# A two-layer graph network: scan flags for 16 features, attributes added from PSUM, gathers written out

**Profiler page.** How to read it: one execution, slowest core, us unless ns; L and a number is a source line. 1 busy time by engine, 2 the same in 40 slices (tenths; PEclk the granted TensorE clock), 3 DMA queues, 4 the chain that set the end, 5 groups by cost and what they waited for, 6 DMA issues and landing times.

```text
span 1118.8 us, 22768 instructions
## 1 busy us (share of the span) xinstructions
PE 1008.4 (90%) x8580; PEld 991.6 (89%) x8580; DVE 955.6 (85%) x1297; ACT 846.3 (76%) x656; POOL 809.8 (72%) x861
## 2 busy tenths in 40 slices
PE   1999999999999999996579999999999999999940
PEld 1999999999999999996579999999999999999940
DVE  8899999998989898996848998989898988898742
ACT  4888898888887888885354888888887888788720
POOL 5777777777777777775647777777777777777745
PEclk9999999999999999998559999999999999999955
DMA  7153534443534343442222333333333333332222
GB/s 192 39 166 99 161 114 145 120 139 95 163 93 138 119 138 119 127 132 59 47 48 54 98 93 85 93 84 93 85 93 85 92 86 85 93 91 67 68 52 32
DMA packets 73286, 111.37 MB, mean 100 GB/s; under 512 B 29138, under 2 KB 62770, under 8 KB 73264
## 3 DMA queue, kind: packets, MB, share of 16 engines
q1 hardware_dynamic: 46512, 90.64, 23.4%
q0 software_dynamic: 26752, 20.45, 12.6%
HBM read 69.37 MB, written 41.65 MB: 99 GB/s over the span
## 4 chain that ended last, share of the span: by engine, by line
POOL 50%; issue 21%; PE 17%; ACT 5%; DVE 4%; DMA 2%; POOLq 0%; ACTq 0%; DVEq 0%
POOL attr L411 28%; POOL gat L411 18%; PE banks L1039 16%; POOL val L454 4%; ACT msg L538 2%; ACT gap L490 1%; ACT onehot L495 1%; DMA attr<-table_d,idx 1%; DVE banks L792 1%; DVE onehot L747 1%; DMA val<-scan_d,end_i 0%; ACT rows L592 0%; ACT rows L590 0%; DVE state L757 0%; ACT rowsel L594 0%
## 5 line engine op out<-in xcount | busy, mean ns | idle before, releaser
L1039 PE MATMUL banks<-parts,onehot 128*128 128x240 f32 x8320 | 966.7, 278 | 40.2 <-DVE onehot L747 22.5
L1039 PEld LDWEIGHTS banks<-parts,onehot 128*128 128x128 f32 x8320 | 953.0, 191 | 50.9 <-issue 19.3
L411 POOL DMA_INDIRECT gat<-table_d,idx x390 | 378.8, 971 | 129.8 <-issue 126.1
L411 POOL DMA_INDIRECT attr<-table_d,idx x390 | 368.2, 944 | 131.2 <-issue 117.6
L747 DVE TENSOR_SCALAR onehot<-keyraw,level 128x2052 fp32r<-128x2052 f16 x156 | 365.6, 2344 | 8.2 <-DVE attr L805 6.8
L529 ACT COPY rows<-state 128x1488 f32<-128x1488 f32 (+1 forms) x52 | 153.0, 2942 | 95.9 <-DVE state L757 63.0
L490 ACT ACTIVATE gap<-keyraw,below 128x2052 f16<-128x2052 f16 x104 | 208.6, 2006 | 3.4 <-issue 1.7
L792 DVE COPY_PREDICATED banks<-mine,banks 128x384 f32<-128x384 uint8 (+1 forms) x416 | 189.6, 456 | 25.2 <-PE banks L1039 12.2
L538 ACT ACTIVATE msg<-attr 128x1488 f32<-128x1488 f32 (+1 forms) x52 | 153.9, 2960 | 66.4 <-DMA attr<-table_d,idx 57.3
L495 ACT ACTIVATE onehot<-gap 128x2052 fp32r<-128x2052 f16 x104 | 199.5, 1918 | 1.7
L757 DVE TENSOR_TENSOR_SCAN state<-banks,msg 128x1536 f32<-128x1536 f32 x50 | 167.8, 3357 | 1.7
(11 more groups left out here) (145 smaller groups left out, 241.5 us busy)
## 6 DMA issues: line engine op xcount, KB each, us to landing
scan_d<-rows SPq DMA_DIRECT2D x50, 744.0 KB, 3.3
keyraw<-key_d SPq DMA_DIRECT2D x52, 513.0 KB
attr<-in_edge_attr_dram SPq DMA_DIRECT2D x24, 744.0 KB, 4.2
gat<-table_d,idx POOLq DMA_INDIRECT x390
attr<-table_d,idx POOLq DMA_INDIRECT x390, 2.4
scan_d<-rows SPq DMA_DIRECT2D x2, 600.0 KB, 3.3
val<-scan_d,end_i POOLq DMA_INDIRECT x50, 2.5
attr<-in_edge_attr_dram SPq DMA_DIRECT2D x1, 651.0 KB, 4.5
```

Source lines behind the costliest of these rows:

```text
L411: nc.gpsimd.indirect_dma_start(out=to[:, t, :], out_offset=None, in_=table_d[L].ap(), in_offset=bass.IndirectOffsetOnAxis(ap=idx[s][:, Q + ...
L1039: last_one = nc.tensor.matmul(ps_gat[j % 2][:, o, 0:Z * D], onehot[s][:, h, q * P:(q + 1) * P], parts[:, h, n, :], start=(h == 0 and o % 2 ...
```

**Starting point.**

| what | value |
|---|---|
| median of 3 runs | 1120.33 us (1118.2 to 1121.77) |
| the profiled execution, its span | 1121.2 us, 1118.8 us |
| busy: TensorE, VectorE, ScalarE, GpSimd | 1008.4, 955.6, 846.3, 809.8 us |
| gathers of layer 0: first start, last start | 22.7, 519.1 us |
| gathers of layer 1: first start, last start | 581.3, 1067.0 us |
| TensorE, second half of a chunk starts at (layer 0; 14 chunks apart) | 241.02, 511.24 us |
| chain that ended last, largest shares | GpSimd 50%, issue 21%, TensorE 17% |

**Reference program.**

```python
h = relu(layernorm(x))
m = relu(h[src] + edge_attr)                       # layer 0
x = x + (1 + eps) * h + segment_sum(m, dst)
h = relu(layernorm(x))                             # layer 1
phi_all = h @ phi_w.T + phi_b
e = (h[dst] - h[src]) @ theta_w.T + theta_b + phi_all[src]
x = x + segment_max(e, dst)
```

**Change tried.** The flags are written for 16 features instead of 48, and one scan over 48 features becomes three over 16 that read the same flags. The two PSUM banks that this frees take a copy, made by ScalarE, of the 15 gathered columns' attributes; VectorE's addition in layer 0 reads its attributes there. GpSimd's loop over pairs of chunks is written out, its gathers read their indices from `src_i` itself, and ScalarE's copies of the indices go; a chunk's gathers wait for the addition (layer 0) or `msg` (layer 1) of two chunks before. In the last chunk the first part is scanned in three too, the second part in one.

```diff
-        keep_flat = banks[:, 4:7, :].rearrange("p b c -> p (b c)")
+        keep_flat = banks[:, 4, 0:FT * (T + 1)]
+        ps_attr = banks[:, 5:7, :].rearrange("p b c -> p (b c)")[:, 0:G * D].rearrange("p (t f) -> p t f", f=D)
...
-            def gather_chunk(L, i, s, last=False):
-                pool.wait_ge(idx_ready[L], 2 * i + s + 1)
-                pool.sem_inc(chunk_begun, 1)
+            def gather_chunk(L, k):
+                s = k % 2
                 to = gat[s][:] if L == 0 else attr[s][:, Q:T, :]
+                if k > 1:
+                    if L == 0:
+                        pool.wait_ge(added, k - 1)
+                    else:
+                        pool.wait_ge(msg_ready[1], k - 1)
                 for t in range(G):
+                    of = k * T + Q + t
                     nc.gpsimd.indirect_dma_start(
                         out=to[:, t, :], out_offset=None, in_=table_d[L].ap(),
-                        in_offset=bass.IndirectOffsetOnAxis(ap=idx[s][:, Q + t:Q + t + 1], axis=0),
+                        in_offset=bass.IndirectOffsetOnAxis(ap=src_i[:, of:of + 1], axis=0),
...
-                with pool.Fori(0, PAIRS - 1) as i:
-                    for s in range(2):
-                        gather_chunk(L, i, s)
-                gather_chunk(L, PAIRS - 1, 0)
-                gather_chunk(L, PAIRS - 1, 1, True)
+                for k in range(CHUNKS):
+                    gather_chunk(L, k)
...
+            def lift_attr(k, s, r):
+                act.wait_ge(attr_in[s], 16 * attr_loads(k, r))
+                act.wait_ge(added, k)
+                nc.scalar.copy(ps_attr, attr[s][:, Q:T, :]).then_inc(lifted, 1)
...
                 spread_keep(L, k, keep)
+                if L == 0:
+                    lift_attr(k, s, r)
...
-                if nexts and L == 0:
-                    load_idx(0, k + 2, s)
...
+            def scan_features(L, to, keep_part, msg_part, width):
+                w = FT * (width + 1)
+                for n in range(NF):
+                    nc.vector.tensor_tensor_scan(to[:, n * w:(n + 1) * w], keep_part, msg_part[:, n * w:(n + 1) * w], 0.0,
+                                                 *scan_ops(L)).then_inc(scanned[L], 1)
...
-                nc.vector.tensor_tensor_scan(state_flat, keep_flat, msg_flat, 0.0, *scan_ops(L)).then_inc(scanned[L], 1)
+                scan_features(L, state_flat, keep_flat, msg_flat, T)
...
             def add_gathered(k, s, r, t0=0, t1=G):
-                dve.wait_ge(attr_in[s], 16 * attr_loads(k, r))
+                dve.wait_ge(lifted, k + 1)
...
-                theirs = attr[s][:, Q + t0:Q + t1, :]
-                return nc.vector.tensor_tensor(theirs, theirs, gat[s][:, t0:t1, :], ALU.add)
+                return nc.vector.tensor_tensor(attr[s][:, Q + t0:Q + t1, :], ps_attr[:, t0:t1, :], gat[s][:, t0:t1, :], ALU.add)
```

**Estimate beforehand.** The prediction took GpSimd's gathers to bound layer 1 and, once its lead was used up, to slow layer 0. It summed 1120.3 - 11 (TensorE's gain) + 0.6 (scans) = 1110 us, 8 times in 10 between 1105 and 1118.

**Outcome.** Change in run time: -0.92%.

The changed kernel takes 1110.2 us (median of 4, 1108.91 to 1110.61) against 1119.92 us for the kernel before. The ratio is 0.9908, with a 95% interval from 0.9895 to 0.992, so it is faster by about 0.9%. The profiled execution took 1108.91 us with a span of 1106.9 us.

What follows compares the result with a forecast made beforehand.

Steps and rivals of the forecast that it cites:

- GpSimd bounds both layers: Back-to-back gathers set the pace: layer 1 costs 18.7 us a chunk against TensorE's 18.36; layer 0's lag uses up GpSimd's lead.
- The stretch goes with the PSUM operand: Layer 0's gathers beside VectorE's addition: attributes in PSUM remove 27 ns over 390 gathers, 10.6 us; last start near 509.5 us.
- TensorE wins up to 13 us, 11 taken: Layer 0's TensorE chunks: up to 14 x 0.94 = 13 us gained by avoiding 19.30 us chunks; 11 us counted.
- the lead: GpSimd's head start over TensorE in layer 0, used up by about 241 us before, predicted to last nearly to the end.
- Three scans cost 0.3 us a chunk: VectorE's three scans for one add some 0.3 us a chunk, inside its slack except +0.6 us for the two last chunks.
- ScalarE is about even and off the path: ScalarE's flags shrink by two thirds of 1.4 us, the 0.2 index copy goes, the PSUM copy costs some 0.8.
- Written-out gathers could raise the issue gap: Rival: fetching 780 gathers lifts GpSimd's gap from 0.30 to 0.33 us, adding 23 us, about 1132 us; slower outcome given 0.10.

**Why the prediction was right, and where its terms were off.**

The main cause is the addition's operand. In layer 0 VectorE added two SBUF tiles in every chunk, and a gather that started while it did so took up to 1.68 us in place of 0.94. With the attributes' copy in PSUM, layer 0's gathers fell from a mean of 971 ns to 945 and the time from 1119.9 to 1110.2 us. With that copy alone left out of the changed kernel, the gathers went to 984 ns and the time to 1122.4 us; with GpSimd's loop and the index copies put back and the attributes' copy in PSUM kept, the time stayed at 1110.0 us. The flags and scans alone on the kernel before gave 1123.1 us: their worth is that they free the two PSUM banks. In the series of these three kernels the kernel before took 1121.2 us.

The forecast was 1110 us, and that it came out within 0.2 us is luck in part: it took 10.3 us off a kernel before of 1120.3, while the medians lie 9.7 us apart, and one of its terms, below, was too large.

- **GpSimd bounds both layers.** Right for the kernel before, where gathers hold 46% of the chain that ended last, and for layer 1: in the changed kernel GpSimd's issue gap is still 0.30 us a gather, and layer 1's gathers take 485.6 us from first to last start where they took 485.7, so that layer only starts earlier, by 11.8 us. In layer 0 of the changed kernel it no longer holds: no gather of layer 0 is on the chain, and TensorE's one-hot matmuls hold 34% of the span, 16% before. The two are near a tie, with 18.7 us a chunk for 15 gathers and 18.35 for TensorE.
- **The stretch goes with the PSUM operand: 10.6 us of gathers, last one near 509.5 us.** Right in mechanism and size: 10.1 us from first to last start. By the forecast's own 10.6 us the last gather would start at 508.5 and not 509.5 (519.1 less 10.6); it starts at 508.3, and 0.7 us of its move come from an earlier first gather. Of the 16 gathers over 1.3 us in the kernel before, 15 stand beside an addition; the other, at 26.58 us, is beside a comparison of VectorE that also reads two SBUF inputs. The Trainium skill, "SBUF — State Buffer", section "Who interferes with whom", says that a VectorE instruction with two SBUF inputs contends with a GpSimd instruction that reads SBUF, as a gather does for its row numbers. The trace agrees: a gather that starts 0.06 us behind an addition with both inputs in SBUF lasts 1.66 us (kernel before, at 329.32 us), and one that starts 0.06 us behind an addition with one input in PSUM lasts 0.95 us (changed kernel, at 323.44 us).
- **TensorE wins up to 13 us, 11 taken.** In the two profiled executions the start of the last half chunk of layer 0 moved from 511.2 to 499.9 us, so 11.3; between the medians the whole gain is 9.7. That the lead would last nearly to the end was too hopeful: TensorE kept 18.35 us a chunk to 350.6 us. From there the eight chunks to 499.87 us average 18.66, close to the 18.7 that 15 gathers take, and seven of VectorE's additions from 342 us on wait for gathered rows, 3.7 us in all. That GpSimd's undisturbed pace is the limit in this last stretch is read from these numbers. It was not tested by a run, and the chain names no gather there (it goes through VectorE's scans and ScalarE's flags and one-hot tiles), so it stays open.
- **Three scans cost 0.3 us a chunk, +0.6 us in the two last chunks.** This term was mis-sized, and the row that it pointed at, one scan of 3.36 us, does not give it. The three scans run from start to end in 3.45 us where the one took 3.36, so they cost 0.09 us; those of the last chunk 2.85 against 2.76. Adding up their own durations (3 x 1198 ns, 3.59 us) counts twice the time in which one begins before the other has ended.
- **ScalarE is about even and off the path.** Right by size: the flags went from 1406 to 585 ns, and the copy to PSUM takes 0.75 us. Off the path too: with the flags and scans alone, which leave ScalarE lighter without that copy, nothing was gained. TensorE's 6.0 us of waits for ScalarE between 240 and 500 us went, and its waits for VectorE rose from 1.2 to 5.5 us.
- **Written-out gathers could raise the issue gap.** They did not: 118.5 us of issue in each layer, 0.30 us a gather, as in the 25 straight-line gathers at each layer's end (the forecast's 50 are those of both layers, and its price for this rival adds up to 1133 us, not 1132). They brought nothing either (1110.2 us with, 1110.0 without).

What was not foreseen is how the loss depends on timing. With the addition back in SBUF and all else as changed, 24 gathers lasted over 1.3 us, against 16 in the kernel before. Their stretch came to 14.9 us against 10.2, and the kernel ended 0.1% above the one before. The flags and scans alone did the same: 23 such gathers, 14.3 us and 0.1%.

**What to carry to other kernels.**

When GpSimd issues gathers back to back, look at the longest of them and at what VectorE does at that moment: a mean of 971 ns with a median of 944 hid 16 gathers of up to 1.68 us. Moving one input of the colliding VectorE instruction to PSUM costs two PSUM banks and a copy on an engine with slack, and nothing on VectorE (0.91 us either way for its addition here). A wait that the profile puts down to a third engine can be the pace of the bottleneck handed on; making that engine's work lighter alone moved the wait and not the time.

**What the runs showed of the hardware.**

Which instruction starts first decides. A gather that starts 0.05 us or more behind the start of an addition of two SBUF tiles is stretched by what is left of the addition less about 0.13 us: 0.85 us left gave 0.72, and in the kernel with the addition back in SBUF 0.75 left gave 0.62. One that starts within 0.02 us of the addition's start, or before it, is not. The timeline of the kernel before has both cases, a start 0.02 us behind and a start 0.12 us ahead:

```profile
176.73 0.94 POOL L411 DMA_INDIRECT gat<-table_d,idx  x1 [0.30 <-issue]
...
176.85 0.90 DVE L818 TENSOR_TENSOR attr<-attr,gat 128x720 f32<-128x720 f32 x1
...
195.44 0.96 DVE L818 TENSOR_TENSOR attr<-attr,gat 128x720 f32<-128x720 f32 x1 [0.53 <-DMA gat<-table_d,idx]
195.46 0.94 POOL L411 DMA_INDIRECT gat<-table_d,idx  x1 [0.30 <-issue]
```

Both gathers keep their 0.94 us. With starts 0.02 us apart the addition takes 0.96 us in place of 0.91; behind a gather that is 0.12 us under way it takes 0.90, so nothing is added. The Trainium skill, "SBUF — State Buffer", section "Summary: rules for kernel authors", says that where a VectorE instruction has two SBUF inputs and the GpSimd instruction reads SBUF, the one that issues second is fully blocked until the first has finished. With the addition ahead the traces agree, but for the 0.13 us. With the gather ahead they do not: an addition that waited out the rest of the gather at 176.73 us would end some 1.7 us after its own start (0.82 left + 0.90, an estimate from these rows), and it took 0.90; the measurement decides.

Two SBUF inputs are not the only way to stretch a gather. In the set-up of both kernels a `TENSOR_SCALAR` of VectorE that reads one SBUF tile starts at 29.7 us and lasts 0.38 us, and the gather that starts 0.07 to 0.08 us behind it, at 29.79 us, lasts 1.12 us. That is the longest gather of layer 0 in the changed kernel. The `TENSOR_SCALAR` that builds the chunks' one-hot tiles, 2.3 us long, does not do so: the gather that starts inside one at 309.70 us (changed kernel) lasts 0.94. What tells the two apart is not shown.
